# Scan stage of an eight-core Trainium2 kernel: the weighing of decays by C times B reads PSUM, and the turns that fill its bank are queued one chunk later

### What does this kernel compute?

```python
xh, Bmat, Cmat = split(silu(conv(x @ W_in)))
Y_diag = einsum('bcln,bcsn,bhcls,bcshp->bclhp', Cc, Bc, exp(segsum(dA)), xh * dt)
states = einsum('bcln,bhcl,bclhp->bchpn', Bc, decay_states, xh * dt)
prevs  = scan of states over the chunks (h * chunk_decay + s)   # each chunk reads the state before it
Y_off  = einsum('bcln,bchpn,bhcl->bclhp', Cc, prevs, exp(A_cum))
Y = (Y_diag + Y_off + xh * D) * silu(z);  out = (rmsnorm(Y) * norm_w) @ W_out @ W_lin + b_lin
```

### Which lines change?

`weigh` multiplies by columns 320 to 448 of the bank `b_x` itself. The copy to SBUF shrinks to 320 columns. The bank is then in use until `weigh` has read it, so filling it for chunk q waits for the weighing of chunk q - 1, and it is queued two chunks ahead and no longer three. ScalarE's copy stands behind its square, no longer before it. `XW`, which is not read in a sequence's last chunk, isn't computed there.

```diff
-        XH = [mem.sb(f"mb_xh{k}", P, 448) for k in range(3)]
+        XH = [mem.sb(f"mb_xh{k}", P, 320) for k in range(3)]
...
 def turn_x(q):
                     wait(pe, S("xh_ready"), q)
+                    wait(pe, S("m_ready"), q)
...
 def outputs(q):
-                    pe.wait_ge(S("x_scaled"), 3 * q + 2)
+                    pe.wait_ge(S("x_scaled"), 3 * q + (2 if c < T - 1 else 1))
...
 TensorE, before the loop: turn_x(1) moves behind project(1, 2), turn_x(2) into the loop
 TensorE, the loop over q:
                     if c != 1:
                         segs(q)
+                    turn_x(q + 2)
                     if c == 0:
                         project(b + 1, 3)
-                    if c != 1:
-                        turn_x(q + 3)
                     if c > 1:
                         project(b + 2, c - 1)
...
                     if c == 1:
                         project(b + 2, 0)
-                        turn_x(q + 3)
...
 def keep_x(q):
                     wait(act, S("x_scaled"), 3 * (q - 2))
-                    wait(act, S("m_ready"), q - 2)
...
-                    act.activation(XH[q % 3][:, :], b_x[:, 0:448], ACT.Copy).then_inc(S("xh_ready"), 1)
+                    act.activation(XH[q % 3][:, :], b_x[:, 0:320], ACT.Copy).then_inc(S("xh_ready"), 1)
...
 ScalarE, before the loop: keep_x(1) moves behind exp(0)
 ScalarE, the loop over q:
-                    keep_x(q + 2)
-
                     if 2 <= q < Q + 2:
                         square(q - 2)
+                    keep_x(q + 2)
...
 def scale(q):
+                    last = q % T == T - 1
+                    if not last:
+                        pool.tensor_tensor(heads(XW[k][:, :]), xh, over_heads(m.DD, q), ALU.mult).then_inc(S("x_scaled"), 1)
-                    pool.tensor_tensor(heads(XW[k][:, :]), xh, over_heads(m.DD, q), ALU.mult).then_inc(S("x_scaled"), 1)
                     pool.tensor_tensor(heads(XD[q % 3][:, :]), xh, m.DH[:, :].unsqueeze(2).broadcast_to([P, HEADS, HD]),
-                                       ALU.mult).then_inc(S("x_scaled"), 1)
+                                       ALU.mult).then_inc(S("x_scaled"), 2 if last else 1)
...
 def weigh(q):
-                    dve.tensor_tensor(es, es, XH[q % 3][:, 320:448].unsqueeze(1).broadcast_to([P, HEADS, P]),
+                    dve.tensor_tensor(es, es, b_x[:, 320:448].unsqueeze(1).broadcast_to([P, HEADS, P]),
                                       ALU.mult).then_inc(S("m_ready"), 1)
```

More of the change, by code:

```diff
@@ L973, in _ @@
                 project(1, 1)
-                turn_x(1)
                 own_rows(0)
@@ L979, in _ @@
                 project(1, 2)
+                turn_x(1)
                 seg(1)
-                turn_x(2)
                 def segs(q):
@@ L1116, in _ @@
                     gate(0, k)
-                for k in range(2):
-                    tap(1, k)
-                    keep_x(k)
+                tap(1, 0)
+                keep_x(0)
+                tap(1, 1)
                 keep_own(0)
@@ L1122, in _ @@
                 exp(0)
+                keep_x(1)
                 seg_rows(1)
```

### What does the profiler show before the change?

The page is one execution under the profiler, slowest core; times in us unless marked ns, Lnnn a source line. Parts: engine busy times, 40 slices in busy tenths (PEclk is TensorE's granted clock), DMA queues, the critical chain, the costliest instruction groups (busy, mean ns, idle before and its releaser), DMA issues. The chain is left out here.

```text
span 703.3 us, 13818 instructions; the slowest of 8 cores (693.0 to 703.3 us)
## 1 busy us (share of the span) xinstructions
PE 617.8 (88%) x3959; PEld 530.4 (75%) x3959; DVE 543.8 (77%) x1561; ACT 460.9 (66%) x944; POOL 408.2 (58%) x574
## 2 busy tenths in 40 slices
PE   3579999999976989999999999999987979987884
PEld 3368998989864778888888888888874567875562
DVE  5338979777757678999999999999964667724896
ACT  1188887878827678888888888888842223405572
POOL 3622554451331378888888998888895452401452
PEclk9989999999976699999999999999995989998898
DMA  7720000000000000000000000000000000000001
GB/s 193 188 73 1 1 1 2 1 1 1 1 1 24 5 9 11 11 11 10 11 12 10 11 12 10 12 11 11 9 1 0 1 0 2 1 0 1 1 1 30
DMA packets 21290, 12.24 MB, mean 17 GB/s; under 512 B 5048, under 2 KB 19360, under 8 KB 21216
## 3 DMA queue, kind: packets, MB, share of 16 engines
q1 hardware_dynamic: 19584, 11.10, 6.3%
q10 hardware_dynamic: 1632, 0.27, 0.2%
HBM read 8.47 MB, written 0.79 MB: 13 GB/s over the span
## 5 line engine op out<-in xcount | busy, mean ns | idle before, releaser
L1235 DVE SCALAR_TENSOR_TENSOR mb_conv<-mb_b_proj,conv_w,mb_conv 128x511 f32<-128x511 f32 (+1 forms) x141 | 104.2, 743 | 7.2 <-ACT mb_conv L1028 4.6
L581 PE MATMUL gat_b_o<-gat_wh,gat_probs_t 128*128 128x128 f32 x512 | 72.1, 285 | 4.8 <-ACT gat_probs_t L669 4.3
L922 PEld LDWEIGHTS mb_b_y<-mb_xdt,mb_seg_exp 128*128 128x128 f32 x512 | 68.8, 195 | 3.6
L1187 POOL TENSOR_TENSOR mb_y_gated<-mb_y,mb_z 128x256 f32<-128x256 f32 x64 | 51.7, 808 | 33.7 <-DVE mb_y L1285 32.7
L581 PEld LDWEIGHTS gat_b_o<-gat_wh,gat_probs_t 128*128 128x128 f32 x512 | 65.4, 200 | 6.2 <-ACT gat_probs_t L669 6.1
L922 PE MATMUL mb_b_y<-mb_xdt,mb_seg_exp 128*128 128x64 f32 x512 | 65.4, 272 | 0.0
L1247 DVE TENSOR_TENSOR mb_seg_exp<-mb_seg_exp,mb_xh 128x512 f32<-128x512 f32 x64 | 56.2, 879 | 5.9 <-ACT mb_seg_exp L1061 5.9
L1168 POOL TENSOR_TENSOR mb_xdt<-mb_xh,dt 128x256 f32<-128x256 f32 x64 | 40.6, 634 | 24.6 <-ACT mb_xh L1073 17.3
L1061 ACT ACTIVATE mb_seg_exp<-mb_b_seg 128x512 f32<-128x512 f32 x64 | 38.3, 598 | 18.4 <-PE mb_b_seg L887 17.5
L1170 POOL TENSOR_TENSOR mb_xd<-mb_xh,d_wide 128x256 f32<-128x256 f32 x64 | 48.0, 751 | 0.0
L654 ACT ACTIVATE gat_leaky<-gat_masked,gat_wh 128x512 f32<-128x512 f32 x64 | 45.5, 716 | 2.1
(11 more groups left out here) (333 smaller groups left out, 1988.4 us busy)
## 6 DMA issues: line engine op xcount, KB each, us to landing
X<-in_x SPq DMA_DIRECT2D x16, 256.0 KB, 6.3
mb_ct<-mb_xbc SPq DMA_DIRECT2D x16, 128.0 KB, 2.2
seg_rows_in<-cum_rows SPq DMA_DIRECT2D x128, 2.0 KB
adj<-in_adj SPq DMA_DIRECT2D x4, 256.0 KB, 4.8
w<-in_L_ffn_W SPq DMA_DIRECT2D x2, 512.0 KB
seg_rows_in<-cum_rows SPq DMA_DIRECT2D x64, 4.0 KB
w<-in_L_ffn_Wo SPq DMA_DIRECT2D x1, 512.0 KB
out<-ex_out SPq DMA_DIRECT2D x2, 256.0 KB, 2.4
```

The lines of the kernel that those rows point to most:

```text
L581: mm = pe.matmul(b_o[u][:, t * P:(t + 1) * P], PT[t % 2][:, s, :], WH[b % RING][:, s, 0:128], start=(s == 0), stop=(s == T - 1))
L922: mm = pe.matmul(bank[:, HD * h:HD * h + HD], ES[q % 4][:, h, :], XDT[q % 2][:, HD * h:HD * h + HD], start=True, stop=True)
L1187: pool.tensor_tensor(YG[q % 2][:, 0:INNER], Y[q % 2][:, :], ZS[b % 2][:, c, :], ALU.mult).then_inc(S("y_ready"), 1)
L1235: op = dve.scalar_tensor_tensor(out=dst, in0=bank_of(b, k)[:, 0:N - back], scalar=m.CW[:, g, 3 - back:4 - back], in1=dst, op0=ALU.mult, op ...
```

### How long did it take before?

| | |
|---|---|
| median of 3 runs | 702.73 us (702.27 to 745.86) |
| the profiled execution: time, span | 705.0 us, 703.3 us |
| spans of the 8 cores | 693.0 to 703.3 us |
| busy share of the span: PE, PEld, DVE | 88%, 75%, 77% |
| busy share of the span: ACT, POOL | 66%, 58% |
| chunk copies to `mb_xh` (64) start | 229.6 to 519.9 us |

### Faster or slower?

New time over old: 1.0154, so slower.

| | before | after |
|---|---|---|
| median | 703.38 us (4 runs) | 713.87 us (4 runs) |
| ratio after to before | | 1.0154, 95% interval 1.0123 to 1.0184 |
| the profiled execution: time, span | | 715.17 us, 713.4 us |
| spans of the 8 cores | | 707.1 to 713.4 us |

The kernel is 1.5% slower, 10.5 us by the medians, beyond the upper end of the range (713). One disturbed run of the kernel before (745.86 us) is in its median but not in the ratio; without it the median is 702.73 us.

A forecast was written before the change was run, and what follows sets the result against it. The prediction took VectorE's full queue for the bound, with TensorE a close second. It summed 702.7 - 8.7 (shorter weighing) + 1.5 (added loop) = 695.5 us, with 685 to 713 us in 8 of 10 cases.

The forecast's parts named there:

- The weighing falls from 879 to 743 ns, which saves 8.7 us: VectorE's weighing, priced like its taps with one PSUM operand: 64 weighings save 0.136 us each, 8.7 us in all.
- VectorE's full queue is the bound: Mid scan stage: VectorE, busy 95.5 of 100 us, sets the pace; TensorE, at 96.9 with holes, is a close second.
- The shorter copy and the dropped scalings are worth nothing: ScalarE's copy loses 128 of 448 columns, GpSimd 16 scalings; neither engine is the bound, so nothing was counted.
- The added loop: ScalarE's copy must wait for TensorE's turns: 0.5 us late with c = 3, less elsewhere, mostly vanishing; 1.5 us taken back.
- TensorE and ScalarE wait for each other, at 0.3 us a chunk, 722 us: Rival: if 0.3 us shows in each of 64 chunks and TensorE is the bound, 722 us; slower by over 2% got 0.15.
- The turns wait for the weighing no longer than TensorE takes to get there: TensorE's turns: their wait for VectorE's weighing should end about when TensorE gets there; no time was counted for it.

### Why was the prediction wrong?

The main cause of the 10.5 us loss is the new order of the queues. Put alone into the kernel before, with the weighing still from SBUF and no bank held, it took 718.61 us against 703.89. ScalarE's copy now waits for turns that TensorE makes in the same round (38.7 us of waiting in 200 us of the stage), and TensorE's projection, ahead of the next turns, waits for what ScalarE has queued behind that copy. Moving ScalarE's exponentials ahead of the copy, in three turns of four, brought the changed kernel from 713.87 to 701.30 us.

- **The weighing falls from 879 to 743 ns, which saves 8.7 us**: right in direction, mis-sized. It took 681 ns, 12.6 us of VectorE's time. The tap that served as a price reads PSUM too, but is another operation.
- **VectorE's full queue is the bound**: borne out for the order of before. With a weighing of three heads instead of four VectorE lost 8.6 us and the kernel 7.4 (697.48 against 704.87). It did not hold in the new order. There the round trip sets the pace: VectorE waited 18.1 us in 200 for TensorE's projection. With the exponentials moved ahead of the copy, the kernel took 701.30 us with the weighing from PSUM and 705.92 with it from SBUF: by the ratios 3.9 us for 15.9 us of shorter weighing, the shorter copy and the dropped scaling included. TensorE was then busy for 98.9 of 100 us by modelled ends.
- **The shorter copy and the dropped scalings are worth nothing**: not shown either way. In the new order as it stands they and the shorter weighing together gave about 4.2 us by the ratios (1.0214 to 1.0154), with intervals that overlap. The copy stands in the round trip there and took 0.44 us instead of 0.54, so a part of the 4.2 may be its own; no run parts them.
- **The added loop costs 0.5 us in turns with c = 3, less elsewhere, and most of it vanishes in TensorE's holes, so 1.5 us in all**: this is the step that failed. The loop was seen and its mechanism named, but its price was taken from one turn of four. The order costs 14.7 us. With c = 3 TensorE's weight load waited 0.70 us, near the 0.5 forecast. But with c = 0 a table load of 1.28 us and three silus of 1.67 us stand behind the copy, and the wait was 0.85 us; with c = 1 it was 0.22 us, behind two gates and another table load; with c = 2 none showed. And the waits did not vanish in TensorE's old holes. Those ahead of the turns of the gated result did shrink, from 8.8 to 2.7 us in 200, but its weight loads now waited 19.1 us for the copy of the turned result.
- **TensorE and ScalarE wait for each other, at 0.3 us a chunk, 722 us**, named as the strongest way to the other side: that mechanism is what happened, at 718.61 us without and 713.87 us with the rest of the change. 14.7 us are 0.23 us a chunk. It came without the condition put to it, that TensorE is the true bound: TensorE was busy for 94.2 of 100 us there, and 96.9 before. The sum had counted 1.5 us for it.
- **The turns wait for the weighing no longer than TensorE takes to get there**: held. That wait summed to 0.8 us in the whole changed kernel. It grew to 11.3 us only when the turns were put right behind the outputs, a kernel that took 704.94 us against 703.89.

So the order cost 14.7 us, and the rest of the change gave about 4 back. The second figure is the difference of two runs (4.7 us by the medians, 4.2 by the ratios) and was not measured apart, so it is no test of the two that they make up the loss.

Two facts of the chip bear on this. First, ScalarE's table loads took 1283 ns each, 32 of them in the stage, before and after alike. The Trainium skill, "ScalarE: Activation LUTs", section "What ACT_TABLE_LOAD costs", gives the load the same length. The loads did not change; the 0.85 us for which TensorE waited behind one of them did, as the round trip now runs through it. Second, the old weighing took 677 to 1220 ns (median 788) with both inputs in SBUF, the new one 673 to 690, and GpSimd's third scaling fell from 751 to 611 ns on the mean. The Trainium skill, "SBUF — State Buffer", section "SBUF: two separate sides", tells that a VectorE operation with two SBUF inputs and a GpSimd operation that reads SBUF take an exclusive pair of ports in turn. The trace agrees. Two lines of the kernel before, and two of the changed one:

```profile
403.39 0.61 POOL L1170 TENSOR_TENSOR mb_xd<-mb_xh,d_wide 128x256 f32<-128x256 f32 x1
403.49 1.06 DVE L1247 TENSOR_TENSOR mb_seg_exp<-mb_seg_exp,mb_xh 128x512 f32<-128x512 f32 x1
```

```profile
415.54 0.62 POOL L1168 TENSOR_TENSOR mb_xw<-mb_xh,dt_decay_out 128x256 f32<-128x256 f32 x1
415.60 0.68 DVE L1246 TENSOR_TENSOR mb_seg_exp<-mb_seg_exp,mb_b_x 128x512 f32<-128x512 f32 x1
```

Behind a scaling that started 0.10 us earlier the weighing from SBUF took 1.06 us; beside one that started 0.06 us earlier the weighing from PSUM took 0.68. The shortest weighing from SBUF (677 ns) is no slower than one from PSUM, so what the read of PSUM saved was waiting for GpSimd, not reading.

Not tried: reading PSUM with the turns still three chunks ahead. C times B would then need 128 columns outside `b_x`; the stage has eight banks in use, of which `mb_b_yt` fills 384 of 512 columns. How the loss divides between the turns' and the copy's move was not tried either.

### What carries over to other kernels?

Where a change makes one engine's operation depend on another's work of the same round, write down the loop through both queues, with everything that stands in each queue between the two ends, in every kind of turn, table loads too, and set its length against the period. The busy shares do not name such a loop: here all of them fell while the kernel slowed. If the loop is longer, move out of it what does not belong to it: here one exponential moved ahead of a copy was worth 12.6 us. A saving on the engine that sets the pace is worth only as much as the distance to the next bound: 7.4 of 8.6 us in the old order, at most 3.9 of 15.9 where TensorE was full.

### What did the runs show that was not expected?

Contention between VectorE and GpSimd moves with the order. VectorE's only other large operation here with both inputs in SBUF, the low half of the projection's input (tile view, ns min/median/max), was in the kernel before

```profile
L1222 DVE TENSOR_TENSOR mb_hts_low<-mamba_HT,mb_hts_high x16: 679/679/1127, 213.7 to 488.6; 128x512 fp32r<-128x512 f32 x16
```

and in the changed one

```profile
L1221 DVE TENSOR_TENSOR mb_hts_low<-mamba_HT,mb_hts_high x16: 683/1191/1197, 216.9 to 500.9; 128x512 fp32r<-128x512 f32 x16
```

The same instruction went from a median of 679 to 1191 ns, as it came to lie beside GpSimd's additions and scalings. On the mean it was 1118 ns with the new order alone, and fell back to 758 when the exponentials were moved ahead of the copy. Over 16 sequences that took back 6.2 us (1110 - 720 ns on the mean) of the 12.6 us which the weighing had saved on VectorE. It is unlikely to be a cause of the loss: TensorE's matmuls waited for this result for 6.3 us in all before and 6.1 after, and VectorE was busy for only 87.9 of 100 us.
